# A batched feed-forward layer on sparse spikes: the result rows go out by an accumulating scatter instead of gather, add and scatter; the one-hot is made by five comparisons with fp16 slot numbers, and VectorE's work stands in another order

## The diff under test

- `get_rows`, `rows_in` and `finish_rows` are gone. ScalarE copies the network's output out of PSUM (`keep_rows`), and GpSimd scatters it with an adding DMA (`compute_op=ALU.add`) onto the rows already in `out`.
- So that the sum is right, the network's bias matmul takes two rows instead of one: row 1 is b2, row 0 is zero while `resting` is computed and minus `resting` afterwards. What is added is then the difference to `resting`.
- `rows_stored` is split in two semaphores, one for each buffer of `rows_out`.
- VectorE's share of the one-hot: five comparisons of 128 x 128 with a column as the scalar and fp16 slot numbers, instead of one broadcast comparison of 128 x 640 with fp32 slot numbers. GpSimd makes the fp16 copy at the start, and the count of constants goes from 15 to 16.
- In VectorE's loop `mark_active` of the next group stands after two scans (before: four), `count_before` after three (five), `make_place` after five (six); three scans stand behind `make_pick` (one), and the loop no longer waits for the network's output.

```diff
-                nc.tensor.matmul(ps_y[:], ones32[0:1], b2_row[:], start=True, stop=False)
+                nc.tensor.matmul(ps_y[:], ones32[0:2], bias_rows[:], start=True, stop=False)
...
+            def keep_rows(g, k, it):
+                act.wait_ge(y_ready, g + 2)
+                if g >= 2:
+                    act.wait_ge(rows_stored[k % 2], g // 2 * 16)
+                nc.scalar.copy(rows_out[:, k % 2], ps_y[:]).then_inc(y_used, 1)
+
...
-            nc.scalar.copy(resting[:], ps_y[:].unsqueeze(1).to_broadcast([P, PTILES, H])).then_inc(y_used, 1)
+            act.wait_ge(bias_cleared, 1)
+            nc.scalar.copy(resting[:], ps_y[:].unsqueeze(1).to_broadcast([P, PTILES, H]))
+            nc.scalar.activation(bias_rows[0:1], ps_y[0:1], ACT.Copy, scale=-1.0).then_inc(y_used, 1)
...
                 ahead(g, 1, make_pick)
+                keep_rows(g, k, it)
                 ahead(g, 3, lambda g, k, it: make_rates(g, k, it, [0]))
                 ahead(g, 1, keep_slot_in)
...
-                nc.vector.tensor_tensor(pick[:, :PICKS], slot_no[:].unsqueeze(1).to_broadcast([P, PICKS, SLOTS]),
-                                        place[:, k % 2, :PICKS].unsqueeze(2).to_broadcast([P, PICKS, SLOTS]),
-                                        ALU.is_equal).then_inc(pick_ready, 1)
-
-            def finish_rows(g, k, it):
-
-                dve.wait_ge(rows_loaded, g * 16 + 16)
-                dve.wait_ge(y_ready, g + 2)
-                nc.vector.tensor_tensor(rows_out[:, k % 2], ps_y[:], rows_in[:, k % 2], ALU.add).then_inc(y_used, 1)
+                for t in range(PICKS):
+                    last = nc.vector.tensor_scalar(pick[:, t], slot_no16[:], place[:, k % 2, t:t + 1], None, ALU.is_equal)
+                last.then_inc(pick_ready, 1)
...
             for g in range(GROUPS):
                 it, k = divmod(g, RING)
-                ahead(g, 2, lambda g, k, it: scans(g, k, it, range(0, LOTS // 2)))
+                ahead(g, 2, lambda g, k, it: scans(g, k, it, [0, 1]))
                 ahead(g, 1, mark_active)
-                ahead(g, 2, lambda g, k, it: scans(g, k, it, [4]))
+                ahead(g, 2, lambda g, k, it: scans(g, k, it, [2]))
                 ahead(g, 1, count_before)
-                ahead(g, 2, lambda g, k, it: scans(g, k, it, [5]))
+                ahead(g, 2, lambda g, k, it: scans(g, k, it, [3, 4]))
                 ahead(g, 1, make_place)
                 ahead(g, 2, lambda g, k, it: make_third(g, k, it, 0))
-                ahead(g, 2, lambda g, k, it: scans(g, k, it, [6]))
                 ahead(g, 1, count_extra)
                 ahead(g, 1, make_pick)
-                ahead(g, 2, lambda g, k, it: scans(g, k, it, [7]))
+                ahead(g, 2, lambda g, k, it: scans(g, k, it, [5]))
                 ahead(g, 2, lambda g, k, it: make_spikes(g, k, it, [0]))
+                ahead(g, 2, lambda g, k, it: scans(g, k, it, [6, 7]))
                 ahead(g, 2, reach_of)
                 ahead(g, 2, lambda g, k, it: make_third(g, k, it, 1))
+                ahead(g, 2, tell)
                 ahead(g, 2, lambda g, k, it: make_spikes(g, k, it, [1]))
-                ahead(g, 2, tell)
-                finish_rows(g, k, it)
...
+            nc.gpsimd.tensor_copy(slot_no16[:], slot_int[:]).then_inc(consts_made, 1)
...
-            def get_rows(row_, rows):
-                return nc.gpsimd.indirect_dma_start(rows, None, x_rows, bass.IndirectOffsetOnAxis(row_[:, 0:1], 0),
-                                                    bounds_check=last_row, oob_is_err=False)
-
-            def put_rows(row_, rows):
+            def add_rows(row_, rows):
                 return nc.gpsimd.indirect_dma_start(out_rows, bass.IndirectOffsetOnAxis(row_[:, 0:1], 0), rows, None,
-                                                    bounds_check=last_row, oob_is_err=False)
+                                                    bounds_check=last_row, oob_is_err=False, compute_op=ALU.add)
...
             for g in range(GROUPS):
                 it, k = divmod(g, RING)
-                if g >= 2:
-                    pool.wait_ge(rows_stored, (g - 1) * 16)
-                pool.wait_ge(row_ready, g + 1)
-                get_rows(row[k], rows_in[:, k % 2]).then_inc(rows_loaded, 16)
                 ahead(g, 2, rest)
...
                 pool.wait_ge(y_used, g + 2)
-                put_rows(row[k], rows_out[:, k % 2]).then_inc(rows_stored, 16)
-            pool.wait_ge(rows_stored, GROUPS * 16)
+                pool.wait_ge(row_ready, g + 1)
+                add_rows(row[k], rows_out[:, k % 2]).then_inc(rows_stored[k % 2], 16)
+            for k in range(2):
+                pool.wait_ge(rows_stored[k], GROUPS // 2 * 16)
```

More of the change, by code:

```diff
@@ L46, in ffn_kernel @@
     out_v = out.rearrange("b s h -> (b s) h").rearrange("(g q p k) h -> g q p k h", q=PARTS, k=PTILES, p=P)
-    x_rows = x.rearrange("b s h -> (b s) h")
     out_rows = out.rearrange("b s h -> (b s) h")
@@ L75, in ffn_kernel @@
         row = [sb(f"row{k}", [P, 1], U32) for k in range(RING)]
-        rows_in = sb("rows_in", [P, 2, H])
         rows_out = sb("rows_out", [P, 2, H])
@@ L84, in ffn_kernel @@
         row_x = sb("row_x", [P, 1], U32)
-        rows_in_x = sb("rows_in_x", [P, H])
-        rows_out_x = sb("rows_out_x", [P, H])
         cond_sb = sb("cond_sb", [B, H])
@@ L95, in ffn_kernel @@
         b1_sb = sb("b1_sb", [IK, P])
-        b2_row = sb("b2_row", [1, H])
+        bias_rows = sb("bias_rows", [2, H])
         b1_col = sb("b1_col", [P, IK])
@@ L104, in ffn_kernel @@
         slot_no = sb("slot_no", [P, SLOTS])
+        slot_no16 = sb("slot_no16", [P, SLOTS], FP16)
         slot_int = sb("slot_int", [P, SLOTS], I32)
@@ L144, in ffn_kernel @@
         table_made = sem("table_made")
-        rows_cleared = sem("rows_cleared")
+        bias_cleared = sem("bias_cleared")
         b1_kept = sem("b1_kept")
@@ L171, in ffn_kernel @@
         row_ready = sem("row_ready")
-        rows_loaded = sem("rows_loaded")
         pre_ready = sem("pre_ready")
@@ L176, in ffn_kernel @@
         y_used = sem("y_used")
-        rows_stored = sem("rows_stored")
+        rows_stored = [sem(f"rows_stored{k}") for k in range(2)]
         rested = [sem(f"rested{k}") for k in range(RING)]
-        x_place, x_pick, x_gather, x_step, x_row, x_in, x_pre, x_hid, x_sum, x_y, x_got, x_added, x_stored, x_next = [
+        x_place, x_pick, x_gather, x_step, x_row, x_in, x_pre, x_hid, x_sum, x_y, x_stored, x_next = [
             sem(n) for n in ("x_place", "x_pick", "x_gather", "x_step", "x_row", "x_in", "x_pre", "x_hid", "x_sum", "x_y",
-                             "x_got", "x_added", "x_stored", "x_next")]
-        CONSTS = 15
+                             "x_stored", "x_next")]
+        CONSTS = 16
         block = ctx.enter_context(nc.Block())
@@ L352, in _ @@
             pe.wait_ge(rest_hid_ready, 1)
+            pe.wait_ge(small_loaded, 16 * 2)
+            pe.wait_ge(bias_cleared, 1)
             outer_bias()
@@ L449, in _ @@
             act.dma_start(b1_sb[:], b1.rearrange("(k p) -> k p", p=P)).then_inc(small_loaded, 16)
-            act.dma_start(b2_row[:], b2.rearrange("(a h) -> a h", a=1)).then_inc(small_loaded, 16)
+            act.dma_start(bias_rows[1:2], b2.rearrange("(a h) -> a h", a=1)).then_inc(small_loaded, 16)
             make_rates(0, 0, 0, [0])
@@ L488, in _ @@
             nc.vector.memset(table[:], 0.0).then_inc(table_made, 1)
-            nc.vector.memset(rows_in[:], 0.0).then_inc(rows_cleared, 1)
-            nc.vector.memset(rows_in_x[:], 0.0).then_inc(rows_cleared, 1)
+            nc.vector.memset(bias_rows[0:1], 0.0).then_inc(bias_cleared, 1)
             dve.wait_ge(cond_turned, 1)
@@ L704, in further_rounds @@
                         take(pool, x_row)
-                        get_rows(row_x, rows_in_x[:]).then_inc(x_got, 16)
                         nc.gpsimd.reg_add(further, further, 16)
                         take(pool, x_y)
-                        pool.wait_ge(x_got, further)
                         pool.wait_ge(out_stored[k], (it + 1) * (16 * PARTS))
-                        nc.gpsimd.tensor_tensor(rows_out_x[:], y_x[:], rows_in_x[:], ALU.add).then_inc(x_added, 1)
-                        take(pool, x_added)
-                        put_rows(row_x, rows_out_x[:]).then_inc(x_stored, 16)
+                        add_rows(row_x, y_x[:]).then_inc(x_stored, 16)
                         pool.wait_ge(x_stored, further)
@@ L725, in rest @@
                                accum_op=ALU.add).then_inc(rested[k], 16)
-            pool.wait_ge(rows_cleared, 2)
             make_sure(0, 0, 0)
```

## The program it belongs to

```python
rates = relu(x) * 0.001
def step(voltage, rate_t):
    for _ in range(4):
        voltage = voltage + rate_t
        spikes = floor(voltage)
        voltage = voltage - spikes
    return voltage, spikes
_, all_spikes = scan(step, cond, swapaxes(rates, 0, 1))
s = swapaxes(all_spikes, 0, 1) / 0.001
h = relu(einsum('bsh,hi->bsi', s, W1) + b1)
return x + einsum('bsi,ih->bsh', h, W2) + b2
```

## Where the time went without the edit

| what | value |
|---|---|
| median of 3 runs | 166.29 us (166.25 to 167.66) |
| profiled execution | 165.47 us, span 163.7 us |
| VectorE (DVE) busy | 131.8 us, 80% |
| TensorE (PE) busy | 117.2 us, 72% |
| ScalarE (ACT) busy | 88.4 us, 54% |
| GpSimd (POOL) busy | 36.2 us, 22% |
| mean granted TensorE clock | 0.872 of full speed |

### Profiler output for the unedited kernel

How to read it: one execution, slowest core, us unless ns; L and a number is a source line. 1 busy time by engine, 2 the same in 40 slices (tenths; PEclk the granted TensorE clock), 3 DMA queues, 4 the chain that set the end, 5 groups by cost and what they waited for, 6 DMA issues and landing times.

```text
span 163.7 us, 2992 instructions
## 1 busy us (share of the span) xinstructions
PE 117.2 (72%) x1149; PEld 101.1 (62%) x1149; DVE 131.8 (80%) x178; ACT 88.4 (54%) x175; POOL 36.2 (22%) x43
## 2 busy tenths in 40 slices
PE   1548864506989358969796569997887598698940
PEld 1337644405968358849786577897667477687830
DVE  2699999999999569999999995989999999321010
ACT  3476732953467615584577707379397714293500
POOL 6000000000650003702900270009300910222210
PEclk9999996555799957995999955799999969999998
DMA  4999700000299997899999949965696186610100
GB/s 132 287 397 418 312 2 0 4 0 8 50 186 187 252 264 156 283 335 242 389 249 235 356 138 264 271 269 214 120 159 254 35 159 123 258 54 4 53 2 26
DMA packets 9867, 29.27 MB, mean 179 GB/s; under 512 B 1075, under 2 KB 3170, under 8 KB 9842
## 3 DMA queue, kind: packets, MB, share of 16 engines
q0 software_dynamic: 2944, 10.03, 31.4%
q1 hardware_dynamic: 6832, 18.88, 31.1%
q10 hardware_dynamic: 66, 0.04, 0.1%
HBM read 11.57 MB, written 9.44 MB: 128 GB/s over the span
## 4 chain that ended last, share of the span: by engine, by line
DVE 40%; PE 33%; DMA 8%; issue 8%; ACT 4%; POOL 3%; POOLq 1%; DVEq 0%
DVE sums L508 26%; PE ps_y L316 13%; DMA rows_in<-in_x_dram,row 8%; PE ps_h L310 8%; DVE third L527 5%; DVE spikes L537 3%; PE ps_x L250 3%; ACT rates L397 3%; PE ps_y L319 2%; PE ps_s L286 2%; PE ps_m L302 2%; DVE w_rest L585 1%; DVE w_parts L598 1%; PE ps_m L262 1%; DVE rows_out L574 1%
## 5 line engine op out<-in xcount | busy, mean ns | idle before, releaser
L508 DVE TENSOR_TENSOR_SCAN sums<-rates,v_scan 128x512 f32<-128x512 f32 x64 | 78.4, 1261 | 1.6 <-ACT rates L397 1.6
L397 ACT ACTIVATE rates<-ps_x 128x1024 f32<-128x1024 f32 x32 | 31.0, 1019 | 19.1 <-PE ps_x L250 19.1
L316 PE MATMUL ps_y<-w_sb,hid 128*128 128x256 f32 x144 | 37.0, 415 | 0.0
L316 PEld LDWEIGHTS ps_y<-w_sb,hid 128*128 128x128 f32 x144 | 29.1, 207 | 7.6 <-issue 2.3
L310 PE MATMUL ps_h<-slot_in,w_parts 128*128 128x128 f16 x384 | 29.7, 244 | 4.8 <-issue 3.9
L250 PE MATMUL ps_x<-ident,x_sb 128*128 128x128 f32 x128 | 22.9, 338 | 11.2 <-issue 4.4
L310 PEld LDWEIGHTS ps_h<-slot_in,w_parts 128*128 128x128 bf16 x384 | 27.2, 112 | 4.6 <-issue 3.2
L428 ACT ACTIVATE hid<-ps_h,b_col 128x128 f32<-128x128 f32 x64 | 18.2, 375 | 21.5 <-PE ps_h L310 21.5
L687 POOL DMA_INDIRECT out_dram<-rows_out,row x8 | 11.3, 1414 | 81.9 <-issue 40.7
L250 PEld LDWEIGHTS ps_x<-ident,x_sb 128*128 128x128 f32 x128 | 18.7, 174 | 13.3 <-issue 7.9
L537 DVE SCALAR_TENSOR_TENSOR spikes<-sums,third 128x1024 f16<-128x1024 f32 x16 | 19.2, 1209 | 0.2
(11 more groups left out here) (60 smaller groups left out, 74.3 us busy)
## 6 DMA issues: line engine op xcount, KB each, us to landing
x_sb<-resting POOLq DMA_DIRECT2D x8, 1024.0 KB, 10.4
out_dram<-x_sb SPq DMA_DIRECT2D x16, 512.0 KB, 7.4
x_sb<-in_x_dram SPq DMA_DIRECT2D x15, 512.0 KB, 8.5
w_sb<-in_L_ffn_W_dram SPq DMA_DIRECT2D x2, 1024.0 KB, 9.4
x_sb<-in_x_dram SPq DMA_DIRECT2D x2, 256.0 KB, 3.2
rows_in<-in_x_dram,row POOLq DMA_INDIRECT x8, 3.8
out_dram<-rows_out,row POOLq DMA_INDIRECT x8, 3.3
cond_sb<-in_cond_dram ACTq DMA_DIRECT2D x1, 32.0 KB, 1.8
```

Source lines behind the costliest of these rows:

```text
L316: return nc.tensor.matmul(ps_y[:], hid[:, i], w2_sb[:, i], start=False, stop=(i == IK - 1))
L397: nc.scalar.activation(rates[:, k % 2, half, q * PB:(q + 1) * PB].rearrange("p b (m t) c -> p (b m) t c", t=PTILES), ps_x[n % 2][:].rearra ...
L508: nc.vector.tensor_tensor_scan(out=sums[:, k % 2, half, b].rearrange("p s c -> p (s c)"), data0=r, data1=r, initial=v0_scan[:, half, bass. ...
```

## A guess before measuring

VectorE was taken to bound the kernel until about 140 us, then TensorE's network for the last two groups, a copy and a scatter. Sum: 166.3 - 2.5 - 1.2 - 1.5 - 1.3 + 0.2 + 0.8 + 0.7 = 161.5 us, range 158.3 to 164.8.

## Timing with the edit

The edit cost 3.9% of the run time.

The changed kernel takes 173.25 us (median of 4, 173.06 to 173.56) against 166.69 us for the kernel before beside it (166.25 to 167.66). The ratio is 1.0387 with a 95% interval of 1.0333 to 1.0442: slower, where 161.5 us was forecast. Every ratio with an interval in this document is taken over the fast runs of both kernels (those within 1.5% of a kernel's fastest), so it can differ from the quotient of the medians, which are over all runs. The profiled execution is 173.56 us with a span of 171.6 us, 7.9 us more than before.

What follows compares the result with a forecast made beforehand.

Steps and rivals of the forecast that it cites:

- Six additions leave VectorE: On VectorE's path, six of the eight `rows_out` additions go, 0.41 us each: 2.5 us less.
- The one-hot in five pieces: On VectorE, about 0.6 us instead of 0.80 us per one-hot, seven or eight on the path: 1.2 us less.
- The early marks: VectorE's marks, due after two scans, wait for TensorE's count in the first round: 0.8 us more.
- The route to a slower kernel: TensorE stalls hold VectorE's marks 2 us in three rounds, comparisons gain nothing, scatter lands later: 168.5 us; slower had chance 0.05.
- The tail, 1.3 us less: After the last spikes, earlier ranking lets TensorE arrive first, where the last count began 1.5 us behind: 1.3 us less.
- The fp16 constant: At the kernel's start, making the fp16 constant costs 0.2 us more.
- the last scatter: At the kernel's end, the last scatter must read and write its rows: about 0.7 us more.
- The 3.1 us wait for the gathered rows: VectorE's wait goes, but TensorE stood still 2.76 us there and marks need its count: half booked, 1.5 us less.

## Afterwards

### Why the prediction was wrong

The main cause of the outcome is the new order of VectorE's work. In each round VectorE gives TensorE a flag (`over`) once the eight scans of a group are done, and later marks the tokens of another group by a count that TensorE makes behind that flag. With the marks after two scans of the next round instead of four, VectorE has 4.93 us of work between flag and marks. TensorE took 4.9 us from the flag to the count in a round of the kernel before at the full clock, and 5.4 to 8.5 us in the changed one, where its clock had fallen or it stood still (a gap within a group of matmuls that waits for no semaphore). VectorE waited 13.6 us at the marks, before 2.0 us. With the old order put back and all else of the change kept, the kernel took 166.95 us against 167.21 us for the kernel before (ratio 0.9995); with the new order put alone into the kernel before, it took 172.79 us (ratio 1.0369); with marks, counts and places alone put back behind four, five and six scans, and the rest of the new order kept, 165.25 us against 167.18 us.

Point by point:

- **Six additions leave VectorE, 2.5 us: the removal was right, the term somewhat too large, and the gain was not to be had.** They are gone from its groups (8 of 413 ns before; 8 copies of 370 ns on ScalarE after). From the start of an addition to the start of the next instruction it was 0.33 us (124.33 to 124.66 us in the kernel before), so six were worth 2.0 us. But VectorE's time only counts as long as VectorE is the last to arrive. In the new order TensorE's count came after it in all six rounds, so the time saved became waiting. With the old order and the rest of the change a round without any wait took 15.37 us, mark to mark, before 15.62 us: 0.25 us less, where additions and one-hot together had been forecast at 0.6 us a round. (Of that round the prediction also said that half is scans; it is 9.8 of 15.65 us, a share that its sum does not use.)
- **The one-hot in five pieces, 1.2 us less: wrong in sign.** Five comparisons of 128 columns took 0.88 us from start to end, the one of 640 columns 0.80 us. In the chain of waits a piece takes 0.16 us (0.81 us for five), where the one of 640 columns took 0.73: the loss is about 0.1 us each time. The sum was also not quite its own: 0.2 us over seven or eight one-hots is 1.4 to 1.6 us, and 1.2 us was booked. The Trainium skill says in "VectorE: DVE Perf Modes", section "The TRN2 errata — SBUF-src ops pay a fixed extra latency per instruction", that many small tiles pay per tile what one large tile pays once; the trace agrees.
- **The early marks, priced at 0.8 us in the first round and at half of the 3.1 us wait in the second: this is the step that failed.** The prediction saw that the marks now need TensorE's count sooner, and checked it against the moments at which the count came in the old order for one round or two. It did not follow the count back to what it waits for. TensorE's program has the matmul on `over` ahead of it, so TensorE cannot run ahead however early it gets its ranks; `over` comes from VectorE after all eight scans of a group. The first wait was 0.62 us where 0.8 was forecast, the next five 1.91, 3.3, 3.3, 1.49 and 0.46 us: 11.1 us in the loop, and 2.5 us in the tail. Part of it could be read from the trace of the kernel before, in its third and fourth rounds:

```profile
74.78 4.79 DVE L508 TENSOR_TENSOR_SCAN sums<-rates,v_scan 128x512 f32<-128x512 f32 x4
79.01 0.54 PE L262 MATMUL ps_m<-ones,spikes 128*128 128x1 f16 x16
...
90.51 4.79 DVE L508 TENSOR_TENSOR_SCAN sums<-rates,v_scan 128x512 f32<-128x512 f32 x4
95.39 0.18 PE L262 MATMUL ps_m<-ones,spikes 128*128 128x1 f16 x1 [2.61 <-issue]
```

  Two scans end 2.4 us behind these starts, at 77.2 and 92.9 us, and the counts ended at 79.55 and 95.57 us. That is 2.3 and 2.7 us of waits that the sum had at nothing. The route to a slower kernel that the prediction named (waits of 2 us at the early marks in three rounds, a scatter that lands later, 168.5 us) had part of the mechanism, the standstills, with too few rounds and without TensorE's clock, and got a chance of 0.05.
- **TensorE's clock was taken as given.** With the one-hot complete 4.7 us ahead of `over` instead of 2.2 us, TensorE reached the wait for `over` sooner and idled for it (8.8 us in the loop and the tail, in five waits). The granted clock in the first layer behind the four longer of these waits, 1.0 to 2.7 us, was 0.50 to 0.52, and half of the first layer took 2.6 to 2.8 us instead of 1.5 us. This lengthened the very loop that VectorE waited for.
- **The tail, 1.3 us less: wrong in sign, it grew by 1.9 us.** The argument was that the last count began 1.5 us behind the last spikes because the ranks came late, and that earlier ranks bring TensorE there first. The chain of the kernel before reads otherwise:

```profile
138.64 1.51 PE ps_h L310 x24
140.15 1.32 issue
141.47 0.54 PE ps_m L262 x16
```

  The first layer ahead of the count was done at 140.15 us, only 0.2 us behind the last spikes, and the other 1.32 us were a standstill. In the changed kernel TensorE was early and waited 2.69 us for the last `over`. The layer then began 1.45 us behind the matmul on `over` and ran at half the clock. The count ended at 148.46 us, 5.0 us behind that `over` and 2.4 us behind the last spikes (before 2.0 us), and the places came 3.2 us behind the marks instead of 2.3.
- **The fp16 constant, 0.2 us, and the last scatter, 0.7 us: right in size.** The loop's first scan began 0.26 us later. That the constant did it is not shown, as with the new order alone, and without the constant, it began 0.35 us later too. The last scatter took 5.4 us from its start to the end of the span, before 4.8 us; it was 5.4 to 5.7 us in all six kernels that add and 4.8 to 4.9 us in the two that do not.
- **The 3.1 us wait for the gathered rows, booked at half.** It is gone, but VectorE waited 1.91 us at the marks of the same round instead, and with the old order put back 2.3 us at marks and places. By the rows alone nothing was to be booked: the count that the prediction put at 60.85 us only began then and ended at 61.46 us, and without the gather VectorE's two scans would have ended near 58.1 us, so that the whole wait would have moved to the marks. In the changed kernel TensorE did not stand still in that round, and the wait was shorter. That TensorE stands still in the middle of its first layer or count was seen before the prediction and rightly counted against the gain, though its effect with only two scans of margin was not. These standstills come at the same places of TensorE's program in all kernels: behind 7 matmuls of the second round's first layer, behind 23 of the third's, behind 14 or 15 of the 16 of the fourth's count. They took anything from nothing to 6.2 us.

What stays open: why the adding scatter with the old order gave no gain. Without the early marks there were still 11.0 us of waits at marks and places (before 5.6 us, and 3.1 us for the gathered rows), nearly all in the rounds with standstills and in the tail, but no run took the standstills away, and what sets their length, which differs from kernel to kernel, is shown only so far as the last section tells. Nor is it settled whether the kernel with marks, counts and places put back (165.25 us) is truly faster than the one before (167.18 us): single runs of either lay over 7 us apart.

### What to carry to other kernels

An early consumer on a busy engine is a wait in disguise: before a stage is moved ahead, follow what it consumes back through the other engine's program order to the last thing that this very engine gives it, and compare the two ways round that loop; here 4.9 us stood against 4.9 us, with nothing left for a slower clock or a standstill. Time taken off the busiest engine is worth something only in rounds in which it arrives last, so count margins per round and not busy shares. A wait put ahead of TensorE's work can be paid twice, once as idle time and once in the clock behind it, as behind four of five waits here.

### What the runs showed of the hardware

- **Standstills of TensorE at fixed places of its program.** The gap was 0.4 to 6.2 us within one group of matmuls that waits for no semaphore. The DMA of the changed kernel from 74 to 80 us, with TensorE standing from 76.9 to 79.2 us:

```profile
q0 software_dynamic: 265, 0.99, 83.5%
q1 hardware_dynamic: 128, 0.50, 20.6%
q8 instruction: 1, 0.02, 1.0%
```

  One packet of 0.02 MB went over the instruction queue, while the other queues held the DMA engines at 104% (packets of several overlap). It was moved at 76.8 us, and TensorE went on at 79.2 us, 2.4 us behind it. In the traces of all eight kernels TensorE went on 2.1 to 2.8 us behind such a packet at every standstill of 0.4 us and more. In the kernel before the packets of this queue were moved at 56.8, 76.5 and 93.1 us and TensorE went on at 59.08, 78.89 and 95.39 us, and with the transposes ahead of the wait for `over` the packet came at 59.8 us and the standstill of 6.19 us ended at 62.18 us. In the second round of the changed kernel the packet came at 55.8 us, ahead of the matmuls, and there was no standstill. That TensorE waits for a block of its instructions would thus explain the places, the length and the end of these gaps. No run moved a packet on purpose, and why some of them come late is not shown. The Trainium skill tells in "Runtime: NRT & Kernel Launch", section "Instruction fetch mechanics", that each engine's instructions stream in by blocks of 16 KiB over a DMA queue, with the cost of a new block mostly hidden; the packet's size agrees, and here the cost was not hidden, if this is the cause.
- **A gap behind the matmul on `over`, where TensorE's loop has its branch and register load.** It was 0.7 to 1.9 us in most rounds of all kernels, 1.4 to 1.6 us in three rounds of the kernel before too. In one round of either kernel (at 92.7 us in the changed one, at 108.4 us before) there was none. It is part of the loop that VectorE waited for; what it is made of, no run separates.
- **The adding scatter.** Its issue took 1.55 us on GpSimd where the plain one took 1.00 us (both in the tail, nothing beside them; 1.55 us in all six kernels that add, 1.00 us in both that do not). It landed after 4.1 us in the median, before 3.3 us; but the plain one took 5.4 us in the kernel with the new order alone, so no price of the adding is read from this.
